# Four-layer graph network on one core: the first layer's source scores as a row through a DRAM scratch in place of two TensorE transposes

## The chip, the cores and the metric

The kernel runs on one core of one Trainium2 chip. The metric is the device time of one execution in microseconds (us), over all 64 graphs. The engines are named as the profile names them: PE (TensorE matmuls), PEld (TensorE weight loads), DVE (VectorE), ACT (ScalarE), POOL (GpSimd) and SP (SyncE, which here only issues DMAs).

## The reference

There are 64 graphs of 256 nodes with 512 features, each with its own dense 256 x 256 adjacency matrix. Four layers follow one another; each computes `h = relu(layernorm(x))` and then `x = x + layer(h, adj)`:

- layer 0, attention: `Wh = h @ W`, scores `leaky_relu(Wh@a1 + (Wh@a2)^T)`, masked to -9e15 where `adj <= 0.5`, softmax over axis 1, then `elu(attention @ Wh)`
- layer 1: `relu((D^-1/2 (A + I) D^-1/2 h) @ K + bias)`
- layer 2: `relu((A h) @ K)`, times a mask of the rows of h that are not all zero
- layer 3: `relu(concat(h, (A h) / deg) @ W^T)`

Everything is float32. The kernel multiplies with a high and a low part of each operand, three products for each (hi x hi, hi x lo, lo x hi).

In layer 0 the kernel doesn't form `Wh` to get the scores. It computes `v1 = W a1` and `v2 = W a2` once, and for each graph the dot products `h.v1` and `h.v2` of every node: 256 source scores and 256 target scores. Each lies as one number per partition and node tile (`wh`, 128 partitions x 2). The target score is used as it lies (a bias per partition). The source score is needed along the free axis, the same 256 numbers on every partition, to be added to the mask. This turning of 256 numbers is what the change is about.

## The kernel before, in words

**Software pipeline.** A step is one layer of one graph; graph g, layer l is step k = 4g + 5l, so each slot holds one step of each stage and the layer of a step is k mod 4. Every engine runs the same loop over slots j, and does in slot j parts of steps j+5 to j-1. The order of the work on each engine is written out by hand; semaphores join the engines. `k.done(...)` counts how many steps of given layers have been reached and gives the value to wait for. Four slots make up one graph's worth of work. The end of a graph's layer 3 lies many slots after its layer 0, so layers of up to five graphs are under way at a time.

**TensorE, slot by slot.** In slot j: `spread(j+2)` where that step is of layer 0; then `gather(j+1)` (T = h^T times the adjacency or, in layer 0, the attention p; 24 matmuls of 256 columns) or, for layer 3, `project_first(j+1)` (T = h times half of W; 24 matmuls of 512 columns); then `project(j)` (O = T^T times W, 24 of 512 columns) or, for layer 3, `gather_last(j)` (the other half of W into X, 24 of 512 columns, and the adjacency times T into O, 12). The spread thus stands at the head of one slot in four: behind `project` of a layer-1 step (the last work of the slot before) and directly ahead of `project_first`, whose operand `ht_hi`, `ht_lo` (h transposed, high and low part) has to be there.

**The spread (line 329).** Two TensorE transposes of `wh[:, g%2, 0, m]`, broadcast to 128 columns, against the identity write the 256 source scores, the same on every partition, into the PSUM tensor X (line 335, inside). X is also the target of `gather_last` and of the few TensorE transposes of h, hence the waits of the spread on `ht_lo_ready`, `scores_ready` and `z_ready`.

**The scores on VectorE.** `dots(j+4)` (line 598) makes the dot products in the slot j = 0 mod 4. `add_mask(j+3)` (606) makes the mask. `mask_scores(j+2)` (613) adds the row in X to the mask of each node tile and takes the row maximum; 617 and 620 make the negative bound. ScalarE then does leaky ReLU and exp (`exps`, 495 and 499), VectorE the reciprocal and the parts `p_hi` and `p_lo` (`softmax_parts`, 625 to 633), which `gather` of layer 0 takes one slot later.

**The transposed h of layer 3.** For graphs 1 to 61 ("carried") it isn't made on TensorE: VectorE transposes 32 x 32 blocks (`turn`, 647), SP moves the blocks with 16 DMAs of 32 KB (`carry`, 276), ScalarE copies out the high part (463) and VectorE subtracts for the low part `ht_lo` (654). For graphs 0, 62 and 63 eight TensorE transposes into X do it (`transpose_h`, 347).

**SP's queue.** SP issues every DMA of the main loop, in program order, and waits in order. In slot j = 0 mod 4 it issues the 16 DMAs of a carry and then the store of a finished graph (296); in j = 1 mod 4 the load of a graph's x (248); in j = 3 mod 4 the adjacency rows (300) and the transposed adjacency (251).

**GpSimd** does the small steps of layernorm (785 to 796), the low part `h_lo` of h (802) and some residual adds (767, 773).

The functions that the change touches:

Of the kernel before, what the change touches and what calls it, by code (L numbers as in the profile page):

```python
# [5 lines left out]
F32 = mybir.dt.float32  # L6
F32R = mybir.dt.float32r
ALU = mybir.AluOpType
# [3 lines left out]
P = 128  # L12
# [5 lines left out]
LOWEST = -3.0e38  # L18
# [4 lines left out]
WEIGHT_ORDER = (0, 1, 2, 4, 3)  # L23
X_BUFS = 6
A_BUFS = 4


class Plan:
# [61 lines left out]
def gnn_kernel(nc, x, adj, adj_t, w_all, a_vecs, bias, out):  # L90
    G, N, F = x.shape
    NT = N // P
# [6 lines left out]
    with ExitStack() as ctx:  # L99
        def sb(name, shape, dt=F32):  # L100
            return ctx.enter_context(nc.sbuf_tensor(name, shape, dt))

        def sem(name):
            return ctx.enter_context(nc.semaphore(name))
# [56 lines left out]
        T = ctx.enter_context(nc.psum_tensor("T", [P, FT, N], F32))  # L161
        O = ctx.enter_context(nc.psum_tensor("O", [P, 2, NT, F], F32))
        X = ctx.enter_context(nc.psum_tensor("X", [P, 2, F], F32))
        wh_rows = X[:, 0, 0:N]

        turned = flat(act_out[:, 1]).rearrange("p (q b n) -> p q b n", q=QUADS, b=FT * NT)
        turned_tiles = flat(act_out[:, 1]).rearrange("p (q c m n) -> p m c q n", q=QUADS, c=FT, m=NT)
# [22 lines left out]
        t_ready, o_ready = sem("t_ready"), sem("o_ready")  # L190
        wh_rows_ready, ht_psum_ready, z_psum_ready = sem("wh_rows_ready"), sem("ht_psum_ready"), sem("z_psum_ready")
        turned_ready, ht_moved = sem("turned_ready"), sem("ht_moved")

        stats_ready, mv_ready, neg_mean_ready, var_ready, rstd_ready, scale_ready, ln_ready = (
            sem("stats_ready"), sem("mv_ready"), sem("neg_mean_ready"), sem("var_ready"), sem("rstd_ready"),
# [22 lines left out]
        def step(k):  # L218
            return Step(plan, k)

        def wait(eng, semaphore, value):
            if value > 0:
                eng.wait_ge(semaphore, value)

        def tiles(dram, g):
            return dram[g].rearrange("(m p) f -> p m f", p=P)
# [12 lines left out]
        @block.sync  # L239
        def _(sp):  # L240
            def load_half(i):
                w, c = half_weight(i)
                if i >= 6:
                    sp.wait_ge(w_lo_ready, i - 3)
                sp.dma_start(stage[i], w_all[w].rearrange("(c p) n -> p c n", p=P)[:, c]).then_inc(stage_in[i], 16)

            def load_x(g):
                sp.dma_start(xs[:, g % X_BUFS], tiles(x, g)).then_inc(x_loaded[g % X_BUFS], 16)

            def load_a(g):  # L250
                sp.dma_start(a_raw[:, g % A_BUFS], tiles(adj_t, g)).then_inc(a_loaded[g % A_BUFS], 16)

            load_x(0)
            sp.dma_start(v_rows[:].rearrange("p v n -> p (v n)"),
                         a_vecs.rearrange("v n -> (v n)").partition_broadcast(P)).then_inc(vectors_in, 16)
            load_half(0)
            load_half(1)
            load_a(0)
            sp.dma_start(a_rows[:], tiles(adj, 0)).then_inc(rows_loaded, 16)
            load_x(1)  # L260
            load_half(2)
            load_half(3)
            load_a(1)
            sp.dma_start(bias_rows[:], bias.partition_broadcast(P)).then_inc(bias_in, 16)
            load_x(2)
            load_half(4)
            load_half(5)
            load_a(2)
            load_a(3)

            def carry(k):

                wait(sp, turned_ready, NT * plan.carried_count(k.k))
                for i in range(QUADS):
                    for o in range(QUADS):
                        sp.dma_start(ht_blocks[k.odd][QUAD * o:QUAD * o + QUAD, :, i],  # L276
                                     turned[QUAD * i:QUAD * i + QUAD, o]).then_inc(ht_moved, 16)

            for j in slots:
                if j in (0, 1):  # L280
                    load_half(6 + 2 * j)
                    load_half(7 + 2 * j)
                if j == 3:
                    sp.wait_ge(w_lo_ready, 2 * WEIGHTS)
                    for g in range(3, X_BUFS):
                        load_x(g)
                old = step(j - 2)
                if old.layer == 3 and old.g + X_BUFS < G:
                    sp.wait_ge(out_stored[old.xb], 16 * (old.g // X_BUFS + 1))
                    load_x(old.g + X_BUFS)  # L290
                if step(j + 3).carried:
                    carry(step(j + 3))
                over = step(j - 1)
                if over.layer == 3:
                    sp.wait_ge(out_ready, over.done(L3))
                    sp.dma_start(tiles(out, over.g), xs[:, over.xb]).then_inc(out_stored[over.xb], 16)
                att = step(j + 1)
                if att.layer == 0 and att.g + 1 < G:
                    sp.wait_ge(deg_ready, att.done(L0))
                    sp.dma_start(a_rows[:], tiles(adj, att.g + 1)).then_inc(rows_loaded, 16)  # L300
                pre = step(j + 3)
                if pre.layer == 2 and pre.g + A_BUFS < G:
                    sp.wait_ge(a_lo_ready, pre.done(L2))
                    load_a(pre.g + A_BUFS)
            for b in range(X_BUFS):
                sp.wait_ge(out_stored[b], 16 * len(range(b, G, X_BUFS)))

        @block.tensor
        def _(pe):
# [18 lines left out]

            def spread(k):
                wait(pe, wh_ready, k.done(L0, DOTS))  # L330
                wait(pe, ht_lo_ready, NT * plan.psum_last(k.k - 1))
                wait(pe, scores_ready, k.done(L0, NT, back=4))
                wait(pe, z_ready, k.done(L3, NT, back=5))
                for m in range(NT):
                    last = nc.tensor.transpose(wh_rows[:, m * P:m * P + P],  # L335
                                               wh[:, k.g % 2, 0, m:m + 1].to_broadcast([P, P]), ident[:])
                last.then_inc(wh_rows_ready, 1)

            def transpose_h(k):
                wait(pe, h_ready, k.done(ALL, NT))  # L340
                wait(pe, z_ready, k.done(L3, NT, back=4))
                wait(pe, scores_ready, k.done(L0, NT, back=3))
                for half in range(2):
                    for f in range(HALF * half, HALF * half + HALF):
                        for m in range(NT):
                            c = (f % HALF) * N + m * P
                            last = nc.tensor.transpose(X[:, half, c:c + P], h[:, k.odd, m, f * P:f * P + P], ident[:])
                    last.then_inc(ht_psum_ready, 1)
# [49 lines left out]
            def gather_last(k):  # L398
                if k.g == 0:
                    wait(pe, w_lo_ready, 2 * WEIGHT_ORDER.index(3) + 2)  # L400
                wait(pe, scores_ready, k.done(L0, NT, back=-1))
                for n in range(NT):
                    h_times(k, X[:, n], n, 3).then_inc(z_psum_ready, 1)
                for n in range(NT):
                    c = slice(n * P, n * P + P)
                    o_free(pe, k, n)
                    parts = []
                    for m in range(NT):
                        wait(pe, t_lo_ready, k.part(ALL, NT, m))
                        u = slice(HALF * m, HALF * m + HALF)  # L410
                        parts.append((a_hi[:, k.ab, m, c], a_lo[:, k.ab, m, c], flat(t_hi[:, k.odd, u]), flat(t_lo[:, k.odd, u])))
                    product(O[:, k.odd, n], parts).then_inc(o_ready, 1)

            for j in slots:
                if step(j + 2).layer == 0:
                    spread(step(j + 2))
                if step(j + 1).layer in L012:
                    gather(step(j + 1))
                if step(j + 1).layer == 3:
                    project_first(step(j + 1))  # L420
                if step(j + 2).layer == 3 and not step(j + 2).carried:
                    transpose_h(step(j + 2))
                if step(j).layer in L012:
                    project(step(j))
                if step(j).layer == 3:
                    gather_last(step(j))
# [125 lines left out]
        def _(dve):  # L552
# [39 lines left out]
            def dots(k):  # L592
                for m in range(NT):
                    wait(dve, h_ready, k.part(ALL, NT, m))
                    for v in range(2):
                        n = 2 * m + v
                        wait(dve, wh_ready, k.part(L0, DOTS, n - 2) if n >= 2 else k.done(L0, DOTS, back=1))
# [10 lines left out]

            def mask_scores(k):
                wait(dve, mask_ready, k.done(L0))  # L610
                wait(dve, wh_rows_ready, k.done(L0))
                for m in range(NT):
                    nc.vector.tensor_tensor_reduce(
                        out=scores[:, m], in0=wh_rows, in1=mask_add[:, m], scale=1.0, scalar=LOWEST, op0=ALU.add,
                        op1=ALU.max, accum_out=s_max[:, m:m + 1]).then_inc(scores_ready, 1)
                wait(dve, scores_ready, k.done(L0, NT))
                nc.vector.scalar_tensor_tensor(s_neg_max[:], s_max[:], -1.0, wh[:, k.g % 2, 1], ALU.mult,
                                               ALU.subtract).then_inc(neg_max_ready, 1)
# [232 lines left out]
```

## Time and profile before

| | |
|---|---|
| device time, median of 3 runs (lowest to highest) | 2566.74 us (2566.56 to 2567.17) |
| the profiled execution's own time | 2567.61 us |
| its span, first to last instruction | 2565.7 us |
| mean granted TensorE clock | 0.993 |
| busy: PE, PEld, DVE, ACT, POOL | 2491.4, 2151.6, 2000.7, 1398.7, 1212.0 us |
| DMA | 141.35 MB, 338321 packets, mean 55 GB/s |

Busy times are sums of the spans of an engine's instructions with overlaps counted once; each engine can be idle while it waits for a semaphore. In the timeline a row is a start, a duration, the engine, the line, the operation and its operands, and, in square brackets, how long the engine sat idle before it and what ended that; "x2" means that two instructions alike are merged into one row. Matmuls overlap: a 512-column matmul is shown as 0.39 us, and they start 0.227 us apart. So for TensorE the distance from start to start is what one costs, not the duration.

### The profile page before, as it was taken

The page shows a single profiled execution, that of the slowest core. Times are in us where ns is not written, and L with a number is a line of the kernel's source. Part 1 is how long each engine was busy: PE and PEld are TensorE (multiplying, and loading weights), DVE is VectorE, ACT ScalarE, POOL GpSimd, SP SyncE. Part 2 cuts the span into 40 slices and gives each one's busy share as a digit, 9 for nine tenths or more (in the row PEclk, how much of TensorE's full clock was granted, in tenths as well). Part 3 has the DMA queues.
Part 4 walks back from the last instruction along what each step waited for, and adds up shares of the span by engine and source line. Part 5 has one row for each costly group of instructions (what it writes and reads, how often), then busy time and mean ns, then how long its engine had stood idle before and what let it go on. Part 6 is the DMA issues. An engine that isn't in the chain of part 4 may idle for free.

```text
span 2565.7 us, 40515 instructions
## 1 busy us (share of the span) xinstructions
PE 2491.4 (97%) x13216; PEld 2151.6 (84%) x13216; DVE 2000.7 (78%) x4373; ACT 1398.7 (55%) x2571; POOL 1212.0 (47%) x1607
## 2 busy tenths in 40 slices
PE   2799999999999999999999999999999999999998
PEld 2688888888888888888888888888888888888887
DVE  6787887877877878788787787787787788788853
ACT  3555555555555555555555555556555555555542
POOL 2454545545544544544544544544544545445431
PEclk8899999999999999999999999999999999999999
DMA  4112122122122121122121221221221221221110
GB/s 143 42 38 59 50 58 58 47 61 56 49 62 51 53 62 50 55 62 49 55 62 48 56 62 48 57 62 47 57 62 46 59 62 45 59 63 45 43 34 25
DMA packets 338321, 141.35 MB, mean 55 GB/s; under 512 B 269760, under 2 KB 302528, under 8 KB 338112
## 3 DMA queue, kind: packets, MB, share of 16 engines
q1 hardware_dynamic: 338112, 138.75, 20.2%
q8 instruction: 108, 1.77, 0.3%
q14 instruction: 101, 0.83, 0.1%
HBM read 73.14 MB, written 33.55 MB: 42 GB/s over the span
## 4 chain that ended last, share of the span: by engine, by line
PE 95%; DVE 1%; issue 1%; POOL 1%; ACT 1%; SPq 0%; DMA 0%; POOLq 0%; ACTq 0%; DVEq 0%
PE O L314 46%; PE T L314 35%; PE X L314 13%; PE X L335 1%; POOL h_lo L802 0%; SPq L276 0%; ACT h L442 0%; DMA act_out<-w_all 0%; POOL xs L767 0%; DVE ht_lo L654 0%; DVE p_lo L633 0%; DVE scores L566 0%; DVE w_lo L556 0%; DVE ln_stats L584 0%; POOL ln_scale L788 0%
## 5 line engine op out<-in xcount | busy, mean ns | idle before, releaser
L802 POOL TENSOR_TENSOR h_lo<-h,h_hi 128x512 fp32r<-128x512 f32 x384 | 534.3, 1413 | 354.4 <-ACT h_hi L448 354.4
L442 ACT ACTIVATE h<-xs,ln_bias,ln_scale 128x512 f32<-128x512 f32 x512 | 396.0, 811 | 423.6 <-POOL ln_bias L796 423.6
L314 PE MATMUL O<-w_hi,t_hi 128*128 128x512 f32 x1536 | 597.8, 389 | 0.0
L314 PE MATMUL O<-w_lo,t_hi 128*128 128x512 f32 x1536 | 597.5, 389 | 0.0
L314 PE MATMUL O<-w_hi,t_lo 128*128 128x512 f32 x1536 | 597.5, 389 | 0.0
L639 DVE TENSOR_TENSOR t_lo<-T,t_hi 128x512 fp32r<-128x512 f32 x512 | 347.6, 689 | 297.1 <-ACT t_hi L454 297.1
L454 ACT CAST t_hi<-T 128x512 fp32r<-128x512 f32 x512 | 298.1, 583 | 417.7 <-PE T L314 417.7
L767 POOL TENSOR_TENSOR xs<-xs,act_out 128x512 f32<-128x512 f32 x128 | 164.0, 1300 | 591.1 <-ACT act_out L481 556.1
L584 DVE BATCH_NORM_STATS2 ln_stats<-xs 128x6 f32<-128x512 f32 x512 | 327.3, 679 | 18.3 <-POOL xs L773 12.5
L314 PEld LDWEIGHTS O<-w_hi,t_lo 128*128 128x128 f32 x1536 | 288.3, 188 | 59.8
L314 PEld LDWEIGHTS O<-w_hi,t_hi 128*128 128x128 f32 x1536 | 288.3, 188 | 55.3 <-DVE t_lo L639 0.5
L314 PEld LDWEIGHTS O<-w_lo,t_hi 128*128 128x128 f32 x1536 | 288.3, 188 | 54.9
L314 PE MATMUL T<-a_hi,h_hi 128*128 128x256 f32 x1024 | 288.1, 281 | 0.9 <-DVE t_lo L639 0.9
L314 PE MATMUL T<-a_lo,h_hi 128*128 128x256 f32 x1024 | 287.6, 281 | 0.0
L314 PE MATMUL T<-a_hi,h_lo 128*128 128x256 f32 x1024 | 287.6, 281 | 0.0
L314 PE MATMUL T<-w_hi,ht_hi 128*128 128x512 f32 x512 | 205.4, 401 | 7.4 <-DVE ht_lo L654 7.4
L654 DVE TENSOR_TENSOR ht_lo<-h,ht_hi 128x512 fp32r<-128x512 f32 x122 | 183.3, 1541 | 32.0 <-ACT ht_hi L463 32.0
L448 ACT CAST h_hi<-h 128x1024 fp32r<-128x1024 f32 x192 | 201.9, 1052 | 4.3 <-PE T L314 2.2
L314 PE MATMUL T<-w_lo,ht_hi 128*128 128x512 f32 x512 | 200.3, 391 | 0.0
L314 PE MATMUL T<-w_hi,ht_lo 128*128 128x512 f32 x512 | 200.0, 391 | 0.0
L314 PE MATMUL X<-w_hi,ht_hi 128*128 128x512 f32 x512 | 199.2, 389 | 0.0
L314 PE MATMUL X<-w_lo,ht_hi 128*128 128x512 f32 x512 | 199.2, 389 | 0.0
(95 smaller groups left out, 5061.9 us busy)
## 6 DMA issues: line engine op xcount, KB each, us to landing
xs<-x SPq DMA_DIRECT2D x64, 512.0 KB, 3.6
out<-xs SPq DMA_DIRECT2D x64, 512.0 KB, 3.0
h<-act_out SPq DMA_DIRECT2D x976, 32.0 KB, 1.9
a_raw<-adj_t SPq DMA_DIRECT2D x64, 256.0 KB, 2.7
a_rows<-adj SPq DMA_DIRECT2D x64, 256.0 KB, 2.7
xs<-w_all SPq DMA_DIRECT2D x6, 512.0 KB, 6.9
act_out<-w_all SPq DMA_DIRECT2D x2, 512.0 KB, 6.6
z<-w_all SPq DMA_DIRECT2D x2, 512.0 KB, 6.4
```

Source lines behind the costliest of these rows:

```text
L314: last = nc.tensor.matmul(psum, s, m, start=(start and n == 0 and i == 0), stop=(stop and n == len(pairs) - 1 and i == 2))
L335: last = nc.tensor.transpose(wh_rows[:, m * P:m * P + P], wh[:, k.g % 2, 0, m:m + 1].to_broadcast([P, P]), ident[:])
L442: nc.scalar.activation(h[:, k.odd, m], xs[:, k.xb, m], ACT.Relu, bias=ln_bias[:, k.quad, m:m + 1], scale=ln_scale[:, k.quad, m:m + 1], acc ...
L448: nc.scalar.copy(h_hi[:, k.odd], h[:, k.odd]).then_inc(h_hi_ready, 1)
L454: nc.scalar.copy(t_hi[:, k.odd, c], T[:, c]).then_inc(t_hi_ready, 1)
L584: nc.vector.bn_stats(ln_stats[:, k.quad, m], xs[:, k.xb, m]).then_inc(stats_ready, 1)
L639: nc.vector.tensor_tensor(t_lo[:, k.odd, c], T[:, c], t_hi[:, k.odd, c].bitcast(F32), ALU.subtract).then_inc(t_lo_ready, 1)
L654: nc.vector.tensor_tensor(ht_lo[:, c], source, ht_hi[:, c].bitcast(F32), ALU.subtract).then_inc(ht_lo_ready, 1)
L767: nc.gpsimd.tensor_tensor(xs[:, k.xb, n], xs[:, k.xb, n], act_out[:, 0, n], ALU.subtract).then_inc(pool_added, 1)
L802: nc.gpsimd.tensor_tensor(h_lo[:, k.odd, m], h[:, k.odd, m], h_hi[:, k.odd, m].bitcast(F32), ALU.subtract).then_inc(h_lo_ready, 1)
```

## The change

For graph g from 3 on, the source scores take another way. SP stores `wh[:, g%2, 0]` (128 partitions x 2 numbers, 8 bytes each) into a DRAM scratch of 1 KB and reads it back, the same 256 numbers to each of the 128 partitions (128 KB in all), into a new SBUF tensor `wh_rows`. There they lie as (q, m), node tile innermost, so VectorE now reads and writes them with a step of two elements. `mask_scores` takes the row from SBUF instead of PSUM. Graphs 0 to 2 stay on the two transposes. In SP's order the store stands in slot j = 0 mod 4 behind the carry and the store of the finished graph; the read stands first in the next slot, ahead of the load of x, and waits for the store to land. Waits on `scores_ready` that guarded X on TensorE are now capped at the third graph, and the spread loses its waits on `ht_lo_ready` and `z_ready`. `dots` gets a wait on an earlier store. The scratch reserved for DMA descriptors is given as 8192.

```diff
+SPREAD = 3
...
-        wh_rows = X[:, 0, 0:N]
+        wh_psum = X[:, 0, 0:N]
+        wh_rows = sb("wh_rows", [P, P, NT])
+        wh_dram = nc.dram_tensor("wh_dram", [P, NT], F32, kind="Internal").ap()
...
+        def blocks(t):
+            return t.rearrange("p (m q) -> p m q", m=NT)
+
+        def sent(k):
+
+            return max(k.done(L0) - SPREAD, 0)
...
+            def scores_out(k):
+                wait(sp, wh_ready, k.done(L0, DOTS))
+                wait(sp, wh_rows_in, 16 * (sent(k) - 1))
+                sp.dma_start(wh_dram, wh[:, k.g % 2, 0]).then_inc(wh_sent, 16)
+
+            def scores_in(k):
+                wait(sp, wh_sent, 16 * sent(k))
+                wait(sp, scores_ready, k.done(L0, NT, back=4))
+                sp.dma_start(wh_rows[:].rearrange("p q m -> p (q m)"),
+                             wh_dram.rearrange("q m -> (q m)").partition_broadcast(P)).then_inc(wh_rows_in, 16)
+
             for j in slots:
+                if step(j + 3).layer == 0 and step(j + 3).g >= SPREAD:
+                    scores_in(step(j + 3))
...
                     sp.dma_start(tiles(out, over.g), xs[:, over.xb]).then_inc(out_stored[over.xb], 16)
+                if step(j + 4).layer == 0 and step(j + 4).g >= SPREAD:
+                    scores_out(step(j + 4))
...
             def spread(k):
                 wait(pe, wh_ready, k.done(L0, DOTS))
-                wait(pe, ht_lo_ready, NT * plan.psum_last(k.k - 1))
                 wait(pe, scores_ready, k.done(L0, NT, back=4))
-                wait(pe, z_ready, k.done(L3, NT, back=5))
...
-                wait(pe, scores_ready, k.done(L0, NT, back=3))
+                wait(pe, scores_ready, NT * SPREAD if k.g else k.done(L0, NT, back=3))
...
-                wait(pe, scores_ready, k.done(L0, NT, back=-1))
+                wait(pe, scores_ready, NT * min(k.done(L0, back=-1), SPREAD))
...
-                if step(j + 2).layer == 0:
+                if step(j + 2).layer == 0 and step(j + 2).g < SPREAD:
                     spread(step(j + 2))
...
                     wait(dve, h_ready, k.part(ALL, NT, m))
+                    wait(dve, wh_sent, 16 * (sent(k) - 2))
...
-                wait(dve, wh_rows_ready, k.done(L0))
+                if k.g < SPREAD:
+                    wait(dve, wh_rows_ready, k.done(L0))
+                    row = blocks(wh_psum)
+                else:
+                    wait(dve, wh_rows_in, 16 * sent(k))
+                    row = wh_rows[:].rearrange("p q m -> p m q")
                 for m in range(NT):
                     nc.vector.tensor_tensor_reduce(
-                        out=scores[:, m], in0=wh_rows, in1=mask_add[:, m], scale=1.0, scalar=LOWEST, op0=ALU.add,
-                        op1=ALU.max, accum_out=s_max[:, m:m + 1]).then_inc(scores_ready, 1)
+                        out=blocks(scores[:, m]), in0=row, in1=blocks(mask_add[:, m]), scale=1.0, scalar=LOWEST,
+                        op0=ALU.add, op1=ALU.max, accum_out=s_max[:, m:m + 1]).then_inc(scores_ready, 1)
...
-    nc = bacc.Bacc("TRN2", target_bir_lowering=False, num_devices=1)
+    nc = bacc.Bacc("TRN2", target_bir_lowering=False, num_devices=1, dynamic_dma_scratch_size=8192)
```

## Rows read from the trace of the kernel before

**Rows 1.** The page, part 4: the chain that ended last, share by engine.
```profile
PE 95%; DVE 1%; issue 1%; POOL 1%; ACT 1%; SPq 0%; DMA 0%; POOLq 0%; ACTq 0%; DVEq 0%
```
**Rows 2.** Busy time by stretch: 144 to 2485 us, and one graph's period.
```profile
core 0: us, PE busy (x) PEld busy (x) DVE busy (x) ACT busy (x) POOL busy (x), PEclk, DMA share, GB/s
144.00:2485.00 2341.00, 2341.00 (x12466) 2023.84 (x12465) 1867.82 (x4093) 1309.69 (x2415) 1141.42 (x1513) 1.00 0.21 54
1187.52:1226.18 38.66, 38.66 (x207) 33.42 (x206) 31.02 (x69) 21.68 (x40) 18.91 (x25) 1.00 0.22 55
```
**Rows 3.** Groups of instructions: the transposes of the spread.
```profile
L335 PE MATMUL X<-ident,wh 128*128 128x128 f32 x128 | 24.7, 275 | 8.1 <-DVE wh L598 7.5 <-issue 0.6
```
**Rows 4.** Timeline of PE around one spread, and the layer-0 gather behind it.
```profile
1225.95 0.39 PE L314 MATMUL O<-w_hi,t_lo 128*128 128x512 f32 x1
1226.18 0.38 PE L335 MATMUL X<-ident,wh 128*128 128x128 f32 x2
1226.32 0.48 PE L314 MATMUL T<-w_hi,ht_hi 128*128 128x512 f32 x1
1226.63 0.40 PE L314 MATMUL T<-w_lo,ht_hi 128*128 128x512 f32 x1
...
1237.29 0.28 PE L314 MATMUL T<-p_hi,h_hi 128*128 128x256 f32 x1
```
**Rows 5.** Timeline of PE at the same place of the order, without a spread.
```profile
2463.07 0.39 PE L314 MATMUL O<-w_hi,t_lo 128*128 128x512 f32 x1
2463.30 0.39 PE L314 MATMUL T<-w_hi,ht_hi 128*128 128x512 f32 x1
2463.52 0.39 PE L314 MATMUL T<-w_lo,ht_hi 128*128 128x512 f32 x1
```
**Rows 6.** Timeline of DVE, 1218 to 1238 us.
```profile
1218.13 0.09 DVE L598 DVE_READ_ACCUMULATOR2_ANT wh<- 128x1 f32 x1
...
1223.03 3.07 DVE L654 TENSOR_TENSOR ht_lo<-h,ht_hi 128x512 fp32r<-128x512 f32 x2 [0.44 <-ACT ht_hi L463]
...
1227.66 0.43 DVE L613 CUSTOM_DVE_ANT_0 scores<-X,mask_add 128x256 f32<-128x256 f32 x1
...
1228.67 0.16 DVE L620 SCALAR_TENSOR_TENSOR s_neg<-s_neg_max 128x2 f32<-128x2 f32 x1
...
1233.32 0.88 DVE L633 SCALAR_TENSOR_TENSOR p_lo<-scores,s_rec,p_hi 128x256 fp32r<-128x256 f32 x2
1234.12 1.29 DVE L639 TENSOR_TENSOR t_lo<-T,t_hi 128x512 fp32r<-128x512 f32 x2
```
**Rows 7.** Timeline near the end of the run, DVE and PE.
```profile
2459.29 1.28 DVE L654 TENSOR_TENSOR ht_lo<-h,ht_hi 128x512 fp32r<-128x512 f32 x2
...
2544.92 1.28 DVE L654 TENSOR_TENSOR ht_lo<-X,ht_hi 128x512 fp32r<-128x512 f32 x2
...
2546.26 0.50 PE L314 MATMUL T<-w_hi,ht_hi 128*128 128x512 f32 x1 [2.50 <-DVE ht_lo L654]
2546.59 0.40 PE L314 MATMUL T<-w_lo,ht_hi 128*128 128x512 f32 x1
```
**Rows 8.** Timeline of POOL and ACT, 1220 to 1245 us.
```profile
1222.55 2.99 POOL L802 TENSOR_TENSOR h_lo<-h,h_hi 128x512 fp32r<-128x512 f32 x2 [0.62 <-ACT h_hi L448]
...
1227.89 0.71 POOL L788 TENSOR_TENSOR ln_rstd<-ln_var,minus_half 128x2 f32<-128x2 f32 x1
...
1230.68 0.89 ACT L495 ACTIVATE scores<-scores,wh 128x256 f32<-128x256 f32 x2
```
**Rows 9.** Timeline of SP's issues; then the page, part 6: count, KB, us to landing.
```profile
1219.12 0.60 SPq L296 DMA_DIRECT2D out<-xs  x1
1222.18 0.37 SPq L248 DMA_DIRECT2D xs<-x  x1
...
out<-xs SPq DMA_DIRECT2D x64, 512.0 KB, 3.0
h<-act_out SPq DMA_DIRECT2D x976, 32.0 KB, 1.9
...
bias_rows<-bias SPq DMA_DIRECT2D x1, 256.0 KB, 10.3
```
**Rows 10.** Timeline of PE: the gather behind the spread of graph 3.
```profile
120.84 0.35 PE L314 MATMUL T<-p_hi,h_hi 128*128 128x256 f32 x1 [4.06 <-issue]
```

More of the change, by code:

```diff
@@ L192, in gnn_kernel @@
         turned_ready, ht_moved = sem("turned_ready"), sem("ht_moved")
+        wh_sent, wh_rows_in = sem("wh_sent"), sem("wh_rows_in")
         stats_ready, mv_ready, neg_mean_ready, var_ready, rstd_ready, scale_ready, ln_ready = (
@@ L330, in spread @@
                 wait(pe, wh_ready, k.done(L0, DOTS))
-                wait(pe, ht_lo_ready, NT * plan.psum_last(k.k - 1))
                 wait(pe, scores_ready, k.done(L0, NT, back=4))
-                wait(pe, z_ready, k.done(L3, NT, back=5))
                 for m in range(NT):
-                    last = nc.tensor.transpose(wh_rows[:, m * P:m * P + P],
+                    last = nc.tensor.transpose(wh_psum[:, m * P:m * P + P],
                                                wh[:, k.g % 2, 0, m:m + 1].to_broadcast([P, P]), ident[:])
```

## The prediction

> **What bounds the kernel now.** I read the chain of waits first: 95% of the span is TensorE [rows 1]. The reader is to see that nothing else can be worth much unless TensorE is made to wait. The second view is the busy time by stretch: from 144 to 2485 us TensorE is busy 2341.00 of 2341.00 us, and one graph's period, from one spread to the next, is 38.66 us without a gap, at full granted clock [rows 2]. The first 144 us and the last 80 have gaps; the change's transposes lie almost all between. So the price of the spread is what it adds to the distance between matmul starts. The group row of the transposes, 24.7 us busy for 128 of them [rows 3], is not that price, since neighbours overlap.
>
> The other engines are read for slack only. In a period VectorE is busy 31.02 of 38.66 us, ScalarE 21.68, GpSimd 18.91 [rows 2]. What has to be found is the operand that is latest when TensorE comes to the place where the spread stood.
>
> **What the change removes.** With the spread, the last matmul of O starts at 1225.95, two transposes follow at 1226.18, the first T at 1226.32 and the second T at 1226.63: from last O to second T 0.68 us [rows 4]. The same place without a spread exists near the end, where no graph's layer 0 is left: O at 2463.07, T at 2463.30, second T at 2463.52, that is 0.45 us [rows 5]. The difference, 0.23 us, is the gross price of a spread: 0.14 for the transposes and 0.08 for a longer first T behind them. Of the 61 spreads removed (graphs 3 to 63), that of graph 3 is worth nothing, as TensorE waits 4.06 us for the softmax chain just behind it anyway [rows 10]. The other 60 make 60 x 0.227 = 13.6 us gross.
>
> **What is late next.** The first T behind the spread reads `ht_hi` and needs `ht_lo` complete. VectorE starts that pair at 1223.03 and needs 3.07 us, so it ends at 1226.10 [rows 6]. In the 59 graphs from 5 to 63 this end lies 0.08 to 0.10 us ahead of the spread's start, so the row stands for all. Without the spread the first T could start at 1226.18, but the weight load ahead of it, which needs the wait to be over, would start with the O matmul before it, at 1225.95. It now comes when `ht_lo` is there. What TensorE does on such a release is seen at the end: `ht_lo` ends at 2544.92 + 1.28 = 2546.20, the first T starts at 2546.26 and the second at 2546.59, 0.39 us after the end [rows 7]. Applied here: second T at 1226.10 + 0.39 = 1226.49, against 1226.63 now and 1226.41 without any wait. The net saving is then 0.14 to 0.15 us a graph, I take 0.145: 60 x 0.145 = 8.7 us. The spread has so far hidden the end of `ht_lo`; about 0.08 us a graph of the gross price turns into a wait on VectorE line 654.
>
> Does the end of `ht_lo` move with the change? Its chain starts from the gather of the slot before and runs over t_hi, h_hi, ht_hi on ScalarE, none of it behind a spread of the same period; VectorE sat 0.44 us idle until ht_hi came [rows 6]. So it keeps its distance to TensorE's work ahead and doesn't come earlier. Its 3.07 us are long because GpSimd's h_lo runs from 1222.55 for 2.99 us [rows 8]; the same two subtractions of a carried graph take 1.28 us where no h_lo runs beside them [rows 7]. I leave this as it is, since neither end of it is edited.
>
> **What the change adds on SP.** Two DMAs a graph. The dot products are done at 1218.22 [rows 6], but SP is busy with the carry and the store of a finished graph until 1219.12 + 0.60 = 1219.72 [rows 9]; they hide the wait. Nothing is put ahead of the carry. The DMA out follows the 512 KB store, which takes 3.0 us from issue to landing (1222.1), so I put its own landing at 1222 to 1223. SP waits for it, and behind that wait stands only the load of x, now at 1222.18 [rows 9]; that goes back by 1 to 2 us and its x is used two slots, some 19 us, later: cost nothing. SP then issues the read (0.37 to 0.65 us, as its other issues). No row shows an 8-byte-per-partition store or a 1 KB row to 128 partitions. The nearest landings are 1.9 us (32 KB, 976 times) and 3.0 us; the upper bound is the bias row to 128 partitions, 10.3 us, though that queued behind the weights at the start [rows 9]. By the nearest, the row lands at 1222.5 + 0.5 + 1.9 to 3.0 = 1225 to 1226; VectorE comes to the scores at 1227.66 [rows 6]. Cost nothing, with some 2 us to spare.
>
> **If the row were late.** Queued behind the waiting scores are all VectorE instructions, the bound of the softmax and then `t_lo` among them. The bound is ready at 1228.83, but ScalarE takes it up at 1230.68 only, being held by the layernorm chain: 1.85 us of cover [rows 6, 8]. From there p_lo ends at 1234.20 and the first half of t_lo at 1234.8, and TensorE asks for them at 1237.29, or 1237.07 after the change [rows 4, 6]: 2.3 us more. So only a row that lands after about 1227.66 + 1.85 + 2.3 = 1231.8 costs anything; from there each microsecond costs one per graph.
>
> **VectorE's own instructions.** Two scores of 0.43 us read SBUF instead of PSUM with a step of two elements. No row shows that step; between 0.3 and 0.9 us each, and the 4 us of cover above takes the difference. The added waits of `dots` are over long before.
>
> Here a page speaks against the change. The row shows it first: ht_lo at 3.07 us beside h_lo, 1.28 us without [rows 6 to 8]. The Trainium skill, "SBUF — State Buffer", section "Who interferes with whom", says that a VectorE instruction with two SBUF inputs and a GpSimd one that reads SBUF exclude each other for a whole instruction, while one SBUF input doesn't contend; the scores go from one SBUF input to two. By that rule, the scores at 1227.66 meet the power of layernorm at 1227.89, 0.71 us [rows 8]; each side would lose under 1 us, which the cover takes, so the sum by the rule and without it is the same 8.7 us. The same page makes the late `ht_lo` of the sum a matter of that exclusion.
>
> A second page bears on the price that no row has. The Trainium skill, "DMA: Bandwidth & Descriptors", section "Anatomy of one DMA", gives about 2 us fixed per DMA (its fit is for another issuing path); by it the row would land at about 1226 too, which agrees with the 1.9 us of the carry.
>
> **Sum.** Against the profiled execution's 2567.61 us (span 2565.7 and 1.9 around it): 2558.9. The median of the runs is 0.87 us lower, so 2566.74 - 8.7 = 2558.0 us. In this case's own range the saving lies between 60 x 0.11 = 6.6 (the release costs 0.03 us more than at the end) and 60 x 0.18 = 10.8: 2556.0 to 2560.2.
>
> **Rivals.**
>
> *The wait doesn't take hold* (0.13). The 0.08 us rest on modelled instruction ends and on `ht_lo` staying where it is. If GpSimd and VectorE interleave otherwise and it ends 0.2 us earlier, the whole 13.6 us come: 2553.1. For it: small shifts could reorder the two; against: 59 graphs agree within 0.02 us and no edit touches them.
>
> *The wait eats all* (0.08). If `ht_lo` came 0.15 us or more later against TensorE than now (the chain moves with the shorter period, or the moves of the carry meet the new DMAs), second T would be back at 1226.63: 2564 to 2567, within the noise. For it: `ht_lo` has no slack left at all; against: the new DMAs are issued after the carry's.
>
> *Slower: the two landings are too long* (0.09). TensorE would stop at the layer-0 gather for p_lo. This begins when the two landings together exceed 1231.8 - 1219.72 - 0.8 (issues) = 11.3 us. With one landing like the bias row, 10.3, and one of 3.0, they are 2.0 us over: 60 x 2.0 = 120 us less 8.7, 2678 us. For it: packets of 8 bytes into DRAM, a read behind a write, and a queue shared with 512 KB transfers; against: 11.3 us is nearly four times the store of 512 KB.
>
> *Ordinary case* (0.70): 2558.0 us.
>
> **Range and chances.** 2552.6 to 2561.5 holds the ordinary case and the first rival, 0.83. A change under 0.2% (5.1 us) can't be told from none. Faster by more: 0.70 + 0.13 = 0.83; within: 0.08 of the second rival and a last 0.01 of the slower one just past its point, 0.09; slower: 0.08.
>
> **What would show it.** Right: no L335 rows behind graph 2; the period from one layer-3 T block to the next 38.51 to 38.52 us instead of 38.66; TensorE's first T behind O with a short wait on VectorE line 654 and the second T 0.39 us after its end; the scores at their place without waiting for a DMA; x loads 1 to 2 us later. Wrong: a period of 38.43 (no wait, first rival), of 38.6 or more (second), or waits of p_lo before the gather and of VectorE line 613's successor on a DMA (third). Also wrong would be a gain from the first 144 us, since the three spreads there stay and the gaps belong to the softmax chain.

## The result and the profile after

The changed kernel takes 2557.61 us (median of 7 runs, 2556.72 to 2560.28), the kernel before 2567.07 us beside it (7 runs, 2566.54 to 2568.11). The ratio is 0.9964, 95% interval 0.9955 to 0.9973. The forecast was 2558.0.

| | before | after |
|---|---|---|
| median, us | 2567.07 | 2557.61 |
| the profiled execution's own time, us | 2567.61 | 2557.61 |
| its span, us | 2565.7 | 2555.8 |
| first T block of the steady part starts at, us | 143.84 | 144.46 |
| last T block with the place of a spread ahead of it starts at, us | 2424.77 | 2417.76 |
| period in most graphs, us | 38.66 | 38.53 |

A T block is the first matmul `T<-w_hi,ht_hi` of a layer 3, the instruction behind which the spread used to hide. The 9.9 us between the spans divide by it: the start is 0.6 us longer, the 59 periods are 7.6 us shorter (2280.9 against 2273.3), the end is 2.9 us shorter (140.9 against 138.0 us from the last such block). So only 7.6 us come from where the forecast put 8.7; a tail it didn't name brought the rest.

The page of the changed kernel: the chain that ended last by engine, and the DMAs that are new or landed otherwise (count, KB each, median us from issue to landing).

```profile
PE 95%; DVE 1%; issue 1%; POOL 1%; ACT 1%; SPq 0%; DMA 0%; POOLq 0%; ACTq 0%; DVEq 0%
...
xs<-x SPq DMA_DIRECT2D x64, 512.0 KB, 5.2
out<-xs SPq DMA_DIRECT2D x64, 512.0 KB, 3.5
h<-act_out SPq DMA_DIRECT2D x976, 32.0 KB, 1.9
...
wh_rows<-wh_dram SPq DMA_DIRECT2D x61, 128.0 KB, 4.3
```

The chain is the same as in [rows 1]. The row takes 4.3 us to land and, by the list of issues, the 1 KB store 4.0; [rows 9] had 1.9 and 3.0 for the nearest.

Now the place where the spread stood, in the timeline of TensorE's matmuls, its weight loads and VectorE.

```profile
1222.90 0.39 PE L340 MATMUL O<-w_hi,t_lo 128*128 128x512 f32 x1
1223.12 0.47 PE L340 MATMUL T<-w_hi,ht_hi 128*128 128x512 f32 x1
1223.43 0.39 PE L340 MATMUL T<-w_lo,ht_hi 128*128 128x512 f32 x1
...
1222.67 0.19 PEld L340 LDWEIGHTS O<-w_hi,t_lo 128*128 128x128 f32 x1
1223.09 0.19 PEld L340 LDWEIGHTS T<-w_hi,ht_hi 128*128 128x128 f32 x1 [0.23 <-DVE ht_lo L684]
...
1219.97 3.07 DVE L684 TENSOR_TENSOR ht_lo<-h,ht_hi 128x512 fp32r<-128x512 f32 x2 [0.44 <-ACT ht_hi L487]
```

Set it beside [rows 4] and [rows 6]. From the last O to the second T it was 0.68 us and is 0.53; where nothing waits it is 0.45 [rows 5]. `ht_lo` ends at 1219.97 + 3.07 = 1223.04, the second T starts 0.39 us after it, as at the end of the run before [rows 7]. The matmul row shows no idle time at all: the wait is on the weight load, 0.23 us behind the one before it. A reader who looks only at gaps between matmuls wouldn't find it.

The waits, who waited for whom (us in total, times, longest), show it in sum, and the second story of this case, the row that comes late:

```profile
DVE scores L643 <- DMA wh_rows<-wh_dram: 71.8, 61, 2.2
...
PEld T L340 <- DVE ht_lo L684: 20.4, 62, 2.7
...
SPq L298 <- DMA wh_dram<-wh: 218.8, 61, 5.2
```

VectorE waits for the row in each of the 61 graphs, 1.2 us in the mean. The forecast had it 2 us early. What follows on VectorE, GpSimd and ScalarE in the same graph:

```profile
1226.88 0.43 DVE L643 CUSTOM_DVE_ANT_0 scores<-wh_rows,mask_add 128x256 f32<-128x256 f32 x1 [2.23 <-DMA wh_rows<-wh_dram]
...
1229.45 1.22 DVE L703 SCALAR_TENSOR_TENSOR xs<-act_out,xs 128x1024 f32<-128x1024 f32 x1
1230.60 0.16 DVE L655 RECIPROCAL s_rec<-s_sum 128x2 f32<-128x2 f32 x1
...
1231.32 1.91 DVE L663 SCALAR_TENSOR_TENSOR p_lo<-scores,s_rec,p_hi 128x256 fp32r<-128x256 f32 x2
1233.15 1.27 DVE L669 TENSOR_TENSOR t_lo<-T,t_hi 128x512 fp32r<-128x512 f32 x2
...
1231.48 2.90 POOL L832 TENSOR_TENSOR h_lo<-h,h_hi 128x512 fp32r<-128x512 f32 x2 [5.33 <-ACT h_hi L472]
...
1229.79 0.19 ACT L523 ACTIVATION_READ_ACCUMULATOR scores<-scores,s_neg 128x1 f32 x1
```

The scores start 3.76 us behind the first T, against 1.34 before. `p_lo` takes 1.91 us instead of 0.88 [rows 6], as it now runs into GpSimd's `h_lo` (this agrees with the exclusion that the Trainium skill, "SBUF — State Buffer", section "Who interferes with whom", describes). The first half of `t_lo`, for which TensorE's gather waits too, ends at about 1233.8:

```profile
1234.11 0.34 PE L340 MATMUL T<-p_hi,h_hi 128*128 128x256 f32 x1
```

The gather starts 0.3 us behind that end, and in the run below in which it has to wait for `t_lo` it starts 0.26 us or more behind it. So nothing is left: the period of this graph is 38.64 us, 0.1 us longer than its neighbours'. It is the latest of the 60; 19 of them have the long `p_lo`. The forecast counted 4.1 us of cover; a delay of 2.4 us (3.76 for 1.34) used it up.

### The profile page after: what moved, and what is told of

The parts are those of the page before. It is cut to its first block, busy times and chain, and to the rows that moved or that the text cites. A ratio compares the mean times of both kernels' runs of the same rounds, so it can differ in the third digit from the quotient of the medians.

```text
span 2555.8 us, 40394 instructions
## 1 busy us (share of the span) xinstructions
PE 2482.3 (97%) x13094; PEld 2135.8 (84%) x13094; DVE 2021.0 (79%) x4373; ACT 1397.8 (55%) x2571; POOL 1224.1 (48%) x1607
## 4 chain that ended last, share of the span: by engine, by line
PE 95%; DVE 1%; issue 1%; POOL 1%; ACT 1%; SPq 0%; DMA 0%; POOLq 0%; ACTq 0%; DVEq 0%
PE O L340 46%; PE T L340 35%; PE X L340 13%; POOL h_lo L832 0%; SPq L287 0%; ACT h L466 0%; DMA act_out<-w_all 0%; POOL xs L797 0%; DVE ht_lo L684 0%; DVE p_lo L663 0%; DVE scores L590 0%; DVE w_lo L580 0%; DVE ln_stats L608 0%; POOL ln_scale L818 0%; DVE t_lo L669 0%
## 5 line engine op out<-in xcount | busy, mean ns | idle before, releaser
L832 POOL TENSOR_TENSOR h_lo<-h,h_hi 128x512 fp32r<-128x512 f32 x384 | 541.0, 1430 | 356.5 <-ACT h_hi L472 356.5
```

Of the source, the lines that this page charges most:

```text
L832: nc.gpsimd.tensor_tensor(h_lo[:, k.odd, m], h[:, k.odd, m], h_hi[:, k.odd, m].bitcast(F32), ALU.subtract).then_inc(h_lo_ready, 1)
```

## The experiments

Two questions were open. Is it the end of `ht_lo` that takes 0.1 us of each spread's 0.227? And did the late row cost anything, or nearly?

**The end of `ht_lo`.** On ScalarE, the copy of ht_hi is put ahead of that of h_hi of the layer-0 step. VectorE can then start `ht_lo` earlier and is through before GpSimd's `h_lo` begins.

```diff
-                if step(j + 3).layer == 0:
-                    high_part(step(j + 3))
                 if step(j + 2).layer == 3:
                     transposed(step(j + 2))
+                if step(j + 3).layer == 0:
+                    high_part(step(j + 3))
```

In the changed kernel:

> The changed kernel with one order changed on ScalarE: the high part of the transposed h (ht_hi) is copied ahead of the high part h_hi of the layer-0 step, so VectorE's ht_lo can start about 1 us earlier and before GpSimd's h_lo takes to the same port. Theory (the end of ht_lo holds the first T matmul back by about 0.1 us a graph): ht_lo ends 1 us or more ahead, the distance from last O to second T falls from 0.53 to 0.45 us, the period from 38.53 to 38.43 us, and the kernel is 60 x 0.10 = 6 us faster than the changed one, near 2551.5 to 2553.5 us. Rival (TensorE pays about 0.1 us a graph for something else, such as the late row): period stays 38.53 us, 2557.6 us.

Measured: 2562.15 us (11 runs, 2560.47 to 2568.0), ratio to before 0.9978 (0.9970 to 0.9987): by the medians slower than the change without it (0.9964, 0.9955 to 0.9973), with intervals that overlap. The place itself did what the theory said. `ht_lo` ends 2.4 us ahead of the first T, the last O to the second T is 0.45 us and most periods are 38.43 us. But 17 of the 59 periods are 38.59 to 39.55 us long. Its waits say why:

```profile
DVE scores L643 <- DMA wh_rows<-wh_dram: 203.1, 61, 4.9
...
PE T L340 <- DVE t_lo L669: 4.9, 12, 0.8
```

TensorE stops at the layer-0 gather, since VectorE comes to `t_lo` late, since the row is late. The 0.1 us a graph was right and the time was wrong: taking one limit away laid the next bare. That is not all of it. What the periods have beyond 38.43 us is 8.6 us in sum, and of the 4.6 us by which this profile is longer than the changed kernel's, 2.0 lie ahead of the first T block (146.41 against 144.46), where the row has no part that was shown. A repeat of this kernel, told of below, came out faster than the changed one.

In the kernel before:

> The same order change on ScalarE, but in the kernel before. Theory: ht_lo was ready before the first T there, behind the spread, so an earlier ht_lo is worth nothing: period 38.66 us, 2567 us (within 1 us). Rival (the earlier ht_lo is worth something by itself): 0.1 us a graph, 2561 us.

Measured: 2567.98 us (2566.61 to 2570.47), ratio 1.0000 (0.9991 to 1.0009), period 38.66 us, though `ht_lo` ends 2.3 us earlier there as well. So its end was no limit while the spread stood in front of it. The spread had hidden it.

**The DMAs left out.** The two DMAs stay for graph 3 only; the later graphs use its row, so this kernel leaves out their own source scores.

```diff
-            return max(k.done(L0) - SPREAD, 0)
+            return min(max(k.done(L0) - SPREAD, 0), 1)
...
-                if step(j + 3).layer == 0 and step(j + 3).g >= SPREAD:
+                if step(j + 3).layer == 0 and step(j + 3).g == SPREAD:
                     scores_in(step(j + 3))
...
-                if step(j + 4).layer == 0 and step(j + 4).g >= SPREAD:
+                if step(j + 4).layer == 0 and step(j + 4).g == SPREAD:
                     scores_out(step(j + 4))
```

> The changed kernel with the two DMAs of the scores for graph 3 only; graphs 4 to 63 use graph 3's row again, so their source scores are not theirs, and nothing waits for a DMA of scores. Theory (the two landings of 4.2 and 4.3 us end in cover): the same time as the changed kernel, 2557 to 2560 us, period 38.53 us. Rival (late rows or their traffic cost the missing 0.1 us a graph): period 38.43 us, 2551 to 2553 us.

Measured: 2557.5 us (5 runs, 2557.05 to 2559.56), ratio 0.9960 (0.9948 to 0.9973), period 38.53 us. The row, late as it is, and its traffic cost the changed kernel nothing that can be measured. It also shows that the runs' scatter of some 2.5 us isn't the row's.

**Why the store lands late.** The store of the scores is put ahead of the 512 KB store of the finished graph.

```diff
+                if step(j + 4).layer == 0 and step(j + 4).g >= SPREAD:
+                    scores_out(step(j + 4))
                 over = step(j - 1)
                 if over.layer == 3:
...
-                if step(j + 4).layer == 0 and step(j + 4).g >= SPREAD:
-                    scores_out(step(j + 4))
```

> The changed kernel with the store of the scores put ahead of the 512 KB store of the finished graph in SP's order. Theory (the scores' store lands late because it queues behind the 512 KB store): its landing falls from 4.2 to about 2 us from issue, VectorE's wait for the row, 71.8 us in all, goes to nearly nothing, the time stays 2557 to 2560 us. Rival (a store of 8 bytes a partition is slow by itself): landing stays near 4 us.

Measured: a single run, 2557.8 us. Issue to landing of the store falls from 4.0 to 3.5 us in the median, no further, and VectorE's wait to 41.6 us in 45 graphs, also because the store is now issued 0.8 us earlier; the row's own landing grows from 4.3 to 4.9 us. Half a theory: 0.5 us of the landing goes with the big store ahead, and 3.5 remain with the carry in flight. The shortest landing of this store in the changed kernel is 2.6 us. What it would be in an idle queue wasn't tried.

**One landing more.** The scores' store is made twice, one after the other.

```diff
             def scores_in(k):
-                wait(sp, wh_sent, 16 * sent(k))
+                for r in range(1):
+                    wait(sp, wh_sent, 32 * (sent(k) - 1) + 16 * (r + 1))
+                    sp.dma_start(wh_dram, wh[:, k.g % 2, 0]).then_inc(wh_sent, 16)
+                wait(sp, wh_sent, 32 * sent(k))
...
-                    wait(dve, wh_sent, 16 * (sent(k) - 2))
+                    wait(dve, wh_sent, 32 * (sent(k) - 2))
```

> The changed kernel with the scores' store made twice, the second after the first has landed, so the row lands one landing (2.5 to 3.5 us) later in every graph. By the forecast's cover (a row may land up to 5.5 us after the first T matmul) most graphs stay unharmed or lose under 1 us: 2560 to 2600 us. By the changed kernel's trace (scores 3.76 us behind the first T leave 0.88 us, so the point is at 4.6 us) nearly every graph loses 1 to 2 us: 2610 to 2680 us. Rival (a late row costs nothing at all): 2558 us.

Measured: a single run, 2784.32 us, more than any of the three. Waits, one graph's rows, and the busy time with the granted clock of the stretch 200 to 2600 us and of 3 us behind one stop:

```profile
DVE scores L646 <- DMA wh_rows<-wh_dram: 306.1, 61, 6.7
...
PE T L343 <- DVE t_lo L672: 156.1, 61, 4.3
...
991.40 0.47 PE L343 MATMUL T<-w_hi,ht_hi 128*128 128x512 f32 x1
...
997.54 0.42 DVE L646 CUSTOM_DVE_ANT_0 scores<-wh_rows,mask_add 128x256 f32<-128x256 f32 x1 [4.61 <-DMA wh_rows<-wh_dram]
...
1003.79 1.27 DVE L672 TENSOR_TENSOR t_lo<-T,t_hi 128x512 fp32r<-128x512 f32 x2
...
1004.72 0.55 PE L343 MATMUL T<-p_hi,h_hi 128*128 128x256 f32 x1 [2.17 <-DVE t_lo L672]
...
1049.00:1052.00 3.00, 3.00 (x15) 2.99 (x15) 1.98 (x9) 0.69 (x2) 2.48 (x5) 0.50 0.28 73
...
200.00:2600.00 2400.00, 2250.80 (x11587) 1927.69 (x11586) 1818.79 (x3865) 1226.52 (x2272) 1092.11 (x1421) 0.97 0.22 54
```

Every graph now stops, for 156.1 / 61 = 2.56 us in the mean. In each of the 60 graphs from 4 on the gather starts 7.2 us (7.15 to 7.31) behind the start of the scores; here 1004.72 less 997.54. In the changed kernel TensorE comes to the gather 11.0 us behind the first T (1234.11 less 1223.12). So the point from which a late row costs time is 11.0 - 7.2 = 3.8 us behind the first T, not 4.6 as I had put it. The 0.88 us from the end of `p_lo` to the gather, which I had read as slack, are what the stopped graphs have too (0.86 in the median). With the scores now 6.6 us behind the first T in the mean (2.7 in the changed kernel), 0.8 us a graph of misplaced point are some 50 us. The second store was about as I had sized it: its own landing is 3.3 us in the median, and it puts the scores back by 3.8.

And 156 us are only part of the 227 us lost: the granted clock of the stretch is 0.97 instead of 1.00, about 70 us by 0.03 x 2400. Behind one stop of 2.62 us (TensorE without a matmul from 1044.9 to 1047.5) it is 0.50, the lower of the two levels, 1.2 GHz for 2.4, from 1049 to 1052 us. So the rival "slower" had its mechanism right and its stops at the right price of one microsecond for each that the row is late, but not the clock that fell behind them: a graph lost 3.7 us (its period is 42.23 us in the mean for 38.53), not 2.6.

**The end of the run.** Graph 61 is taken off the carry, so SP's last 16 DMAs, each 0.65 us to issue, don't hold the last layers.

```diff
-        return 0 < graph < self.graphs - 2
+        return 0 < graph < self.graphs - 3
```

> The kernel before with graph 61 taken off the carry: its h is transposed on TensorE as for graphs 62 and 63. The last carry's 16 DMAs then no longer hold the end of the run. Theory (in the profiled execution of before, 3.1 us of gap and a clock dip worth 1.6 us at 2497 us come from that carry): the gap falls to about 1.7 us, no dip, 2563 to 2566 us; period stays 38.66 us. Rival (the tail is set by something else): 2567 to 2568 us.

> The changed kernel with graph 61 taken off the carry. With the tail made equal in both, the distance between this and e5_tail_before is the change's steady part alone. Theory: 59 periods x 0.13 = 7.6 us less up to 0.6 at the start, so 7.0 to 7.6 us, and the runs at 2560 us that the changed kernel had disappear (scatter under 1.5 us); this kernel near 2556.5 to 2557.5 us. Rival (the change itself shortens the tail): the distance is below 5 us. Rival (the full price of 0.227 us comes and the profile misleads): 13 us.

Measured: before with this edit 2563.80 us (11 runs, 2563.29 to 2566.14), ratio 0.9988 (0.9979 to 0.9996); after with it 2558.34 us (5 runs, 2556.75 to 2559.3), ratio 0.9965 (0.9952 to 0.9977). The first theory holds: 3.5 us were in the last carry of the kernel before, whose gap these rows of its SP and PE timelines show, beside those of the changed kernel.

```profile
2481.78 11.67 SPq L276 DMA_DIRECT2D h<-act_out  x16
...
2497.11 0.69 PE L314 MATMUL T<-w_hi,ht_hi 128*128 128x512 f32 x1 [3.14 <-DVE ht_lo L654]
```

```profile
2474.76 10.40 SPq L287 DMA_DIRECT2D h<-act_out  x16
...
2488.84 0.50 PE L340 MATMUL T<-w_hi,ht_hi 128*128 128x512 f32 x1 [1.89 <-DVE ht_lo L684]
```

In the profile of before the 16 issues took 11.67 us, the longest of them 1.43, and in that of the changed kernel 10.40, each about 0.6; the gap is longer by as much (3.14 against 1.89 us). Behind the gap of before TensorE's clock fell (granted 0.50, the lower level, from 2498 to 2500 us), which cost 1.6 us of the distance to the next T block; in the changed kernel it stayed. The length of the gap doesn't decide that: the clock fell behind 2.36 us in the kernel before with ScalarE's order changed and behind 1.85 us in the run with one landing more, and stayed behind 1.75 to 2.12 us in four others.

Is the shorter end chance, then? The long issues look like it. But the edit gained 3.5 us by the medians in the kernel before and nothing in the changed one (2557.61 to 2558.34, ratios 0.9964 and 0.9965), so it isn't only the one profiled execution whose end is shorter. Whether the change has a part in it is open. The distance of the two kernels with the tail mended is 5.5 us by the medians and 6.8 us by the two profiled spans, under the 7.0 to 7.6 expected, and not below the 5 us of the rival that gave the tail to the change; and the scatter of the changed kernel stayed (2556.75 to 2559.3), so the second half of that theory, that the tail made it, fell. What makes the scatter is open; the start of the run alone differed between traces: the first steady T block lies at 143.7 to 146.4 us in the kernels with this change (148.6 with the landing more).

**Both limits away.** Five edits on the changed kernel: ScalarE's order, the scores' store ahead, graph 61 off the carry, SPREAD = 4, and the load of x only after the row has landed:

```diff
                     sp.wait_ge(out_stored[old.xb], 16 * (old.g // X_BUFS + 1))
+                    wait(sp, wh_rows_in, 16 * sent(step(j + 3)))
                     load_x(old.g + X_BUFS)
```

> The changed kernel with five edits: ScalarE's order as in e1_swap_after; the scores' store ahead of the 512 KB store; the load of x issued only when the row has landed; graph 61 off the carry; graph 3 on the transposes too. Theory (behind the end of ht_lo the landing of the row is the next to hold TensorE, as the twelve short stalls of e1_swap_after at the layer-0 gather for t_lo say): period 38.43 us in every graph, no stall at that gather, the row lands 1 to 2 us earlier; 2567.6 - 59 x 0.227 - 2 for the tail = 2551 to 2553 us. Rival (the row isn't what stalls that gather): stalls stay and it is at 2557 us or more.

Measured: 2549.58 us (5 runs, 2549.21 to 2551.8), ratio 0.9933 (0.9919 to 0.9946), a little under the 2551 to 2553 expected. The period is 38.42 to 38.43 us in all graphs but the first, and TensorE never stops at the layer-0 gather behind the start. The first of these rows, of its DVE timeline, answers to [rows 6], the others, of its PE timeline, to [rows 5]:

```profile
1024.58 1.29 DVE L685 TENSOR_TENSOR ht_lo<-h,ht_hi 128x512 fp32r<-128x512 f32 x2
...
1028.04 0.39 PE L341 MATMUL O<-w_hi,t_lo 128*128 128x512 f32 x1
1028.26 0.39 PE L341 MATMUL T<-w_hi,ht_hi 128*128 128x512 f32 x1
1028.49 0.39 PE L341 MATMUL T<-w_lo,ht_hi 128*128 128x512 f32 x1
```

`ht_lo` takes 1.29 us for 3.07 and ends 2.4 us early; O to second T is 0.45 us. Against the kernel before with its tail mended (2563.80), that is 14.2 us by the medians, and by the T blocks the 59 periods are 13.6 us shorter (2267.3 against 2280.9): the gross price of the spreads is all there.

**Which of the five.** Once without ScalarE's order, once without the two edits on SP's queue:

> e7_all with ScalarE's order as in the changed kernel, so the row is early but the end of ht_lo is late. Theory (two limits, either of which suffices to lose 0.1 us a graph or more): the period is 38.53 us again, 59 x 0.10 = 6 us above e7_all's 2549.6: 2555 to 2557 us. Rival (the early row alone made e7_all fast): 2549 to 2551 us.

> e7_all without its two edits on SP's queue: ScalarE's order is changed, graph 61 is off the carry and graph 3 on the transposes, but the scores' store queues behind the 512 KB store and the load of x shares the rings with the row. Theory (the late row is what stalled e1_swap_after): short stalls at the layer-0 gather for t_lo return, most graphs at 38.43 us and some at 38.6 to 39 us, 2555 to 2560 us. Rival (the start or the tail made e1_swap_after slow): 2549 to 2551 us.

Measured: early row but late `ht_lo` 2557.71 us (5 runs, 2555.55 to 2559.37), ratio 0.9961 (0.9947 to 0.9974), period 38.51 to 38.56 us, VectorE's wait for the row down to 9.5 us. Early `ht_lo` but late row 2550.69 us (5 runs, 2550.42 to 2552.3), ratio 0.9936 (0.9923 to 0.9948), with only two periods above 38.56 us. The first theory holds; of the second its rival does. An early row alone is worth nothing. The late row cost 0.8 us in the periods of that profile (2268.1 against 2267.3), which the medians don't resolve, and not 10. That left the slow first experiment unexplained, as it differs from this kernel only in graph 3 and graph 61. So both ran again, side by side on one chip:

> e1_swap_after once more, now on the same chip as e12_swap_late_row's repeat. It differs from that kernel only in graph 61's carry (3.5 us by e5_tail_before) and graph 3's way. Theory A (the landings differ a little from chip to chip, and e1_swap_after was measured where they were long): 2553 to 2556 us here, with few graphs above 38.5 us. Theory B (graph 3's way or the carry of graph 61 changes the middle of the run): 2560 to 2563 us again, a dozen and more graphs above 38.5 us.

> e12_swap_late_row once more, beside e13_swap_again. Theory A: 3 to 5 us below e13_swap_again, whatever the chip. Theory B: 2550 to 2552 us, 10 us below e13_swap_again.

Measured: 2554.52 us (5 runs, 2551.82 to 2559.03), ratio 0.9948 (0.9935 to 0.9961), and 2550.39 us (5 runs, 2549.9 to 2551.88), ratio 0.9929 (0.9915 to 0.9943): 4.1 us apart. The profiled spans are 4.6 us apart, and 2.7 of that lie behind the last T block, 1.6 in the periods and 0.3 at the start. So the end is the larger part, though less than the 3.5 us that I had taken over from the kernel before. The same kernel was 7.6 us faster than in its first measurement, with 5 periods above 38.56 us instead of 17; by the profiles 6.6 us of that are in the periods and 2.5 at the start, less 1.4 at the end. Theory A holds as far as this goes. The store and the row landed in 4.0 and 4.2 us here, in 4.3 and 4.3 there, and VectorE's wait for the row is 167.1 us for 203.1. Whether the chip or the hour makes them so isn't shown, since nothing ran on the first chip again.

## Why the prediction was right, by its steps

- *TensorE bounds; the gross price is 0.23 us a graph by start-to-start distances.* Right. With both limits away the period fell by 0.23 us, 38.66 to 38.43.
- *Graph 3's spread is worth nothing.* Right, and a little worse than nothing: its late row made the wait before its gather 4.54 us instead of 4.06 [rows 10]. Of the 0.62 us longer start most has another cause, as 0.55 us of it was there already at graph 2's gather, which isn't changed (88.87 and 89.42 us; in the run that only takes graph 61 off the carry of the kernel before it is at 89.33).
- *The spread hid the end of `ht_lo`, which then costs part of the price.* Right, and shown by the pair of swaps: nothing in the kernel before, 38.53 to 38.43 us a period in the changed one. The second T comes 0.39 us after that end, as forecast. The net saving came to 0.13 us a graph instead of 0.145: the second T is 0.15 us earlier, but the T block behind it takes 0.02 us longer. The term is 7.6 us instead of 8.7.
- *Its 3.07 us come from GpSimd's h_lo.* Supported: 1.29 us where the swap separates the two.
- *The row lands at 1225 to 1226, 2 us before VectorE asks.* Wrong. The landings were 4.0 and 4.3 us where I had taken some 2.5 for the first and 1.9 to 3.0 for the second; the nearest rows were other transfers at other places of the queue. The figure of about 2 us fixed that the prediction cites beside them (the Trainium skill, "DMA: Bandwidth & Descriptors", section "Anatomy of one DMA") was too short by about 2 us for each of the two here. And [rows 9] show SP at its earliest: it was through with the big store 6.6 us ahead of the first T there, and 5.4 to 6.6 us ahead over the graphs of the kernel before (5.0 to 6.5 after). The row came up to 2.2 us after VectorE wanted it. The load of x, forecast to go back by 1 to 2 us, went back by 2.5 and cost nothing, as said: VectorE waits for an x only once, as before.
- *A late row has 4.1 us of cover.* Too large by 1.7 us: the point is 3.8 us behind the first T, not 5.5. I had moved the chain as a block. The 1.85 us on ScalarE are there, but three things come on top that cost nothing yet in [rows 6]. Behind the scores VectorE has two steps of layer 1 to do, 2.6 us, and is free for the reciprocal only 0.6 us after ScalarE's exps are through (1230.60, where they end at 1229.98). A later `p_lo` meets `h_lo` on GpSimd and grows by 1.0 us; I had weighed that rule for the scores only. And the gather starts 0.26 us after the half of `t_lo` that it waits for, not at once. Together they are the difference within 0.2 us.
- *VectorE's own two instructions between 0.3 and 0.9 us each.* Right: 0.43 us with the step of two from SBUF, as from PSUM.
- *Cost of the row nothing.* Right in the result, but by luck as much as by reckoning: two misses, the late landings and the smaller cover, left a margin of nothing in the latest graph and 1 us in the mean, as the experiment without DMAs (same time) and the one with one landing more (227 us slower) show. The chance of 0.09 for the slower case was too low for what stood behind it.
- *Nothing said of the end of the run.* An omission. 2.9 of the 9.9 us in the profiles lie there, so the closeness of 2557.6 to 2558.0 is partly luck: by its own terms as measured, 7.6 less 0.6 at the start, the sum would have been 2560.

## What to carry to other kernels

Before taking a short instruction off a full engine, look for the operand that the instruction behind it waits for: if its end lies within a few tenths of a microsecond, the removed instruction was its cover, and the weight load, which comes one matmul ahead, is what will wait. The cheap repair here was an order on another engine: two copies on ScalarE swapped for 0.1 us a graph. A detour over DRAM is two landings at what its queue is carrying at that moment, not at the median of other transfers; count the cover behind it by running the late chain through the work and the port conflicts that it will newly meet. And look at more than one graph: the last operand of TensorE agreed within 0.02 us over 59 graphs, the time at which SP was through with the big store differed by 1.2 us.

## What the runs showed of the hardware

A weight load held back by 0.19 us (1223.09 for 1222.90) cost TensorE 0.08 us (0.53 for 0.45), and it left no idle time in the matmul rows. A stop of 2.6 us in the mean at each graph took the granted clock of the whole stretch to 0.97 (behind one stop 0.50 from 1049 to 1052 us, 1.00 ahead of it), which cost nearly half as much again as the stops themselves. SP's issues are uneven: 16 of them took 10.39 us in many graphs and up to 11.7 in others. And one kernel, whose row came at the edge of its cover, measured 2562.2 us on one chip and 2554.5 on another an hour later, while the kernel before differed by 0.4 us between the two; the cause isn't shown.
